# A graph layer on one core: row weights read from PSUM, one-hot work in quarters, and the mixing stage folded into the join

### What is the reference?

```python
xn = layernorm(x)
# attention over the graph: 8 heads of 64
e = leaky_relu(el[src] + er[dst], 0.2)            # el, er: one number per node and head
a = exp(e - max over dst) / max(sum over dst, 1e-16)
gnn = segment_sum(feat_v[src] * a, dst)
# linear attention over all nodes
q_prime, k_prime = elu(q @ R) + 1, elu(k @ R) + 1  # 8 heads of 32
z = (q_prime @ (k_prime.T @ v)) / (q_prime . k_prime.sum() + 1e-6)
mix = z @ W_out + b_out
x = x + gnn + mix
x = x + moe(layernorm(x))                          # 8 experts, top 2
```

### What does the change do?

The mixing stage is taken out as a stage: `x_mix` no longer exists. Its work is done per tile in the join. There SP loads `agg`, the query features `dq` and `x`. PE forms the eight normalisers of a row with `key_cols` (`key_sums`, 8 columns instead of 256), DVE adds 1e-6 to them (in `lowered`) and inverts them together with the eight sums of the graph attention (`inverted`, 16 columns), ACT spreads them over 256 columns (`widened`), PE turns them into the layout of the features (`by_feature`), DVE multiplies (`shared`), PE adds the bias by a bf16 product and multiplies by `g_mat` (`mixed`), and DVE adds the result (`mixed_in`) behind the graph's part (`gathered_in`). The order over tiles is staggered by hand.

In the edge stage ACT writes the exponentials also to a PSUM bank (`weights_ps`), and `step` reads its weights there. The room comes from the local numbers, which are now spread in quarters through one bank in place of halves through two. `turned_hot` is four instructions of 512 columns, behind DVE's steps 4, 7, 10 and 13; `locals_in` stands at the start and behind PE's steps 2, 5 and 8, `expanded` behind 4, 7, 9 and 11. The edge stage waits for `g_out` instead of `mx_out`.

```diff
-BETWEEN = (7, 9, 12, 14)
+LOCALS_AFTER, TURNED_AT, EXPANDED_AFTER = (2, 5, 8), (4, 7, 10, 13), (4, 7, 9, 11)
...
-        local_all = ps[:, LOCAL * D:(LOCAL + 2) * D]
+        local_part = bank[LOCAL]
+        weights_ps = bank[WEIGHTS][:, 0:P].rearrange("p (s i h) -> p s i h", s=U, i=2)
... SP, join
                 sp.dma_start(da[:, j, :], rows(agg, t)).then_inc(s(f"jn_in{j}"), 16)
-                sp.dma_start(dx[:, j, :], rows(x_mix, t)).then_inc(s(f"jn_in{j}"), 16)
+                sp.dma_start(dq[:, j], rows(q_table, t).rearrange("p (c t) -> p c t", c=2)).then_inc(s(f"jn_in{j}"), 16)
+                sp.dma_start(dx[:, j, :], rows(x, t)).then_inc(s(f"jn_in{j}"), 16)
... POOL, ahead of the gathers
+            pool.wait_ge(s("qf_st0"), 16 * (NT // 2 + 1))
+            pool.wait_ge(s("qf_st1"), 16 * (NT // 2))
... ACT
             def weights(c, v):
                 act.wait_ge(s("e_sub"), c + 1)
+                act.activation(weights_ps, score_cols(v), ACT.Exp)
                 act.activation(score_cols(v), score_cols(v), ACT.Exp).then_inc(s("p_exp"), 1)
...
+            def widened(t):
+                act.wait_ge(s("jn_den"), 3 * t + 3)
+                if t >= 2:
+                    act.wait_ge(s("jn_b"), t - 1)
+                act.activation(wide[:, t % 2, :].rearrange("p (h d) -> p h d", d=HD),
+                               r_den[:, t % PLACES, H:2 * H].unsqueeze(2).broadcast_to([P, H, HD]), ACT.Copy).then_inc(s("jn_wide"), 1)
... DVE
             def step(i, v):
                 row_ = halves(vg[:, v * U + i, :], HALF)
-                weighed(row_, row_, row_[:, :, D // 2:]).then_inc(s("step_pv"), 1)
+                weighed(row_, row_, weights_ps[:, i]).then_inc(s("step_pv"), 1)
...
+            for t in range(-2, NT + 1):
+                if 0 <= t < NT:
+                    gathered_in(t)
+                if t + 2 < NT:
+                    lowered(t + 2)
+                if 0 <= t < NT:
+                    mixed_in(t)
+                if t + 2 < NT:
+                    inverted(t + 2)
+                if 0 <= t < NT:
+                    seen(t)
+                if 0 <= t + 1 < NT:
+                    shared(t + 1)
+                if 0 <= t < NT:
+                    spread_of(t)
+                if t >= 1:
+                    normal(t - 1)
... PE
+            def key_sums(t):
+                j = t % PLACES
+                pe.wait_ge(*past(f"jn_in{j}", 48 * (t // PLACES + 1)))
+                if t == 1:
+                    pe.wait_ge(s("jn_den"), 2)
+                if t >= 2:
+                    pe.wait_ge(s("jn_qn"), t - 1)
+                product(bank[5][:, 2 * P:2 * P + H], [(dq[:, j, c, :], key_cols[:, c, :]) for c in range(2)]).then_inc(s("jn_n"), 1)
+
+            def by_feature(t):
+                pe.wait_ge(s("jn_wide"), t + 1)
+                if t + 1 < NT:
+                    pe.wait_ge(s("jn_den"), 3 * t + 5)
+                for c in range(2):
+                    last = product(bank[5][:, c * P:(c + 1) * P], [(wide[:, t % 2, c * P:(c + 1) * P], ident[:])])
+                last.then_inc(s("jn_b"), 1)
+
+            def mixed(t):
+                pe.wait_ge(s("jn_qn"), t + 1)
+                if t == 0:
+                    pe.wait_ge(s("bo_split"), 8)
+                if t >= 2:
+                    pe.wait_ge(s("jn_x"), t - 1)
+                pe.matmul(bank[6 + t % 2], ones_b[:], b_parts[:], start=True, stop=False)
+                product(bank[6 + t % 2], [(qn[:, t % 2, c, :], g_mat[:, c, :]) for c in range(2)], opened=False).then_inc(s("jn_mm"), 1)
...
+            for t in range(-2, NT + 3):
+                if t + 2 < NT:
+                    key_sums(t + 2)
+                if 0 <= t < NT:
+                    mixed(t)
+                if 0 <= t + 1 < NT:
+                    by_feature(t + 1)
+                if 0 <= t - 2 < NT:
+                    turned(t - 2)
+                if 0 <= t - 3 < NT:
+                    logits(t - 3)
```

More of the change, by code:

```diff
@@ L500, in _ @@
             sp.wait_ge(s("tabs_ready2"), 1)
[L502 to L517, removed]
             def tile_store(d):
@@ L1116, in _ @@
                     r_ = slice(b * HD, (b + 1) * HD)
-                    last = dve.tensor_scalar(ks_diag[r_, c, r_], ones[r_, r_], ks_acc[r_, c:c + 1], None, ALU.mult)
+                    last = dve.tensor_copy(key_cols[r_, c, 4 * c + b:4 * c + b + 1], ks_acc[r_, c:c + 1])
             last.then_inc(s("g_in"), 1)
[L1121 to L1139, removed]
             NL = 9
@@ L1273, in chunk @@
                         continue
+                    if i in TURNED_AT and ahead:
+                        turned_hot(c + 2, TURNED_AT.index(i))
                     if i == 0:
@@ L1306, in chunk @@
                         shifted(c + 1, v_next)
-            dve.wait_ge(s("mx_out"), NT)
+            dve.wait_ge(s("g_out"), 2)
             dve.memset(halves(ps[:, DUMMY * D:(DUMMY + 2) * D], D)[:, :, 0:HALF], 0.0).then_inc(s("dummy_set"), 1)
-            turned_hot(0, 0)
-            turned_hot(0, 1)
+            for q in range(U // V):
+                turned_hot(0, q)
             summed_parts(0)
@@ L1325, in _ @@
             shifted(0, 0)
-            turned_hot(1, 0)
-            turned_hot(1, 1)
+            for q in range(U // V):
+                turned_hot(1, q)
             chunks(dve, chunk)
@@ L1401, in _ @@
             dve.wait_ge(s("step_idx"), NCH + 1)
[L1402 to L1407 removed]
+            bias_parts()
+            for t in range(-2, NT + 1):
[14 more added lines that the diff above has]
+                if t >= 1:
                     normal(t - 1)
@@ L1602, in _ @@
             pe.wait_ge(s("g_out"), 2)
-            def mixed(t, slot):
-                pe.wait_ge(s("mx_qn"), t + 1)
-                wait_past(pe, s("mx_out"), t, 2)
-                product(bank[2 + slot], [(qn[slot][:, c, :], g_mat[:, c, :]) for c in range(2)]).then_inc(s("mx_mm"), 1)
-            def mix(t, j, r):
-                slot = j % 2
-                pe.wait_ge(s(f"mx_q{j}"), r * 16 + 16)
-                wait_past(pe, s("mx_n1"), t, 2)
-                for c in range(2):
-                    last = product(bank[slot][:, c * P:(c + 1) * P], [(ks_diag[:, c, :], qf[:, j, c, :])])
-                last.then_inc(s("mx_norm"), 1)
-                if later(t, 1):
-                    mixed(t - 1, 1 - slot)
-            turns(pe, mix, NT, 4)
-            mixed(NT - 1, 0)
             def expanded(c, b, g):
@@ L1719, in chunk @@
                         factors(c + 1)
-                    elif i in BETWEEN and ahead:
-                        expanded(c + 2, k % 2, BETWEEN.index(i))
                 if more:
@@ L1736, in _ @@
             turned_max(0)
-            for h in range(2):
-                locals_in(1, 1, 0, h)
+            for q in range(U // V):
+                locals_in(1, 1, 0, q)
             for g in range(U // V):
```

163 lines of the change are left out of this document (86 added, 77 removed).

### Where does the old version spend its time?

One profiled execution on the slowest core, in us unless ns is written; L12 is line 12 of the kernel. 1 busy time (PEld: TensorE's weight loads), 2 busy tenths in 40 slices (PEclk: granted clock), 3 DMA queues, 4 the chain that ended last, 5 costly groups with the idle time before them and its releaser, 6 DMA issues. The chain is left out here.

```text
span 2935.4 us, 49484 instructions
## 1 busy us (share of the span) xinstructions
PE 2298.1 (78%) x11249; PEld 1705.6 (58%) x11250; DVE 1850.4 (63%) x3950; ACT 1031.9 (35%) x2749; POOL 1416.0 (48%) x1406
## 2 busy tenths in 40 slices
PE   4899999866668888888888888888655439999900
PEld 4677777622246656565656656655555438888800
DVE  4444444358878778777776787777567524444455
ACT  0111111100055445545444455444456413333300
POOL 0000000060047888887887788876047552222266
PEclk9899999879989889889888999988855559999955
DMA  3112222275436666667666667665399924444499
GB/s 137 49 64 72 64 71 72 82 259 169 159 93 184 185 173 188 190 181 198 191 190 193 181 195 203 190 186 168 124 306 208 179 59 146 143 145 147 130 338 370
DMA packets 231062, 482.93 MB, mean 165 GB/s; under 512 B 49540, under 2 KB 75652, under 8 KB 230824
## 3 DMA queue, kind: packets, MB, share of 16 engines
q0 software_dynamic: 85936, 274.85, 33.4%
q1 hardware_dynamic: 134752, 196.94, 22.2%
q10 hardware_dynamic: 10136, 8.39, 0.9%
HBM read 367.68 MB, written 112.37 MB: 164 GB/s over the span
## 5 line engine op out<-in xcount | busy, mean ns | idle before, releaser
L654 POOL DMA_INDIRECT arena<-v_table,idx x832 | 991.4, 1192 | 440.7 <-PE ps L1676 221.1
L1676 PE MATMUL ps<-arena 128*128 128x260 f32 x3328 | 961.8, 436 | 16.6 <-DVE ps L1241 16.4
L1676 PEld LDWEIGHTS ps<-arena 128*128 128x128 f32 x3328 | 664.9, 213 | 177.7 <-DVE arena L1244 38.7
L793 ACT ACTIVATE arena<-ps x832 | 501.9, 603 | 308.5 <-issue 187.4
L1244 DVE TENSOR_TENSOR arena<-arena 128x512 f32<-128x512 f32 x832 | 560.0, 674 | 0.0
L1487 PE MATMUL ps<-arena 128*128 128x24 bf16 (+4 forms) x1994 | 398.9, 330 | 93.1 <-DMA arena<-q_table 78.9
L1487 PEld LDWEIGHTS ps<-arena 128*128 128x128 f32 (+1 forms) x1994 | 268.3, 192 | 225.2 <-issue 92.4
L1492 PE MATMUL ps<-ident,arena 128*128 128x128 f32 x1128 | 213.5, 307 | 176.1 <-DVE arena L1357 118.8
L1492 PEld LDWEIGHTS ps<-ident,arena 128*128 128x128 f32 x1128 | 151.5, 160 | 196.5 <-DVE arena L1357 123.0
L630 POOL TENSOR_SCALAR ag<-ag 128x1 f32<-128x1 f32 x49 | 10.7, 219 | 488.3 <-DVE ag L1029 488.3
L694 POOL DMA_INDIRECT arena<-xn_table,e_idx x105 | 99.2, 945 | 281.1 <-PE ps L1492 261.7
(11 more groups left out here) (263 smaller groups left out, 3434.4 us busy)
## 6 DMA issues: line engine op xcount, KB each, us to landing
y_table<-arena SPq DMA_DIRECT2D x105, 256.0 KB, 2.5
arena<-in_x SPq DMA_DIRECT2D x98, 256.0 KB, 2.8
arena<-v_table,idx POOLq DMA_INDIRECT x832
v_table<-arena SPq DMA_DIRECT2D x49, 260.0 KB, 2.9
agg<-arena SPq DMA_DIRECT2D x49, 260.0 KB, 3.4
arena<-agg SPq DMA_DIRECT2D x49, 260.0 KB, 7.4
x_mix<-arena SPq DMA_DIRECT2D x49, 256.0 KB, 2.7
arena<-x_mix SPq DMA_DIRECT2D x49, 256.0 KB, 11.0
```

What stands on the lines that cost most here:

```text
L654: pool.indirect_dma_start(vg[:, v * U + i, :], None, v_table, bass.IndirectOffsetOnAxis(ap=idx[:, j, i:i + 1], axis=0))\
L793: act.activation(halves(fin[:, bass.ds(room, DH)], HALF), halves(ps[:, bass.ds(room, 2 * D)], D)[:, :, 0:HALF], ACT.Copy).then_inc(s("act_ ...
L1676: return pe.matmul(sums[h], hot[:, i // V, i % V, :], vg[:, b * U + i, h * HALF:(h + 1) * HALF], start=False, stop=(i == U - 1), skip_grou ...
```

### How long did it take before?

| | |
|---|---|
| median of 3 runs | 2937.3 us (2928.68 to 2940.39) |
| profiled execution | 2937.26 us, span 2935.4 us |
| PE busy | 2298.1 us, 78% of the span |
| DVE busy | 1850.4 us, 63% |
| POOL busy | 1416.0 us, 48% |
| ACT busy | 1031.9 us, 35% |
| mean granted TensorE clock | 0.857 |
| DMA | 482.93 MB, mean 165 GB/s |

### What happened to the run time?

The edit saved 7.1% of the run time.

Median 2729.0 us (4 runs, 2715.7 to 2738.8) against 2937.2 for the kernel before on the same chip (4 runs): ratio 0.929, 95% interval 0.925 to 0.934. Forecast 2745, range 2655 to 2880. The profiled execution took 2728.3 us, its span 2726.4.

The account below looks back on a forecast made before the run. Bounds: in the edge stage, POOL's gathers and the VectorE/TensorE loop within a microsecond; in the join, DMA. 2937.3 - 199 (mixing stage) - 94 (edge stage) + 101 (join) = 2745 us, range 2655 to 2880.

Parts of the forecast that it names:

- The mixing stage, -199: Before the edge stage: with the stage gone, only filling the ring remains; `both_ends(0)` moves from 815.2 to 616, -199 us.
- The edge stage, -94: Edge stage: freed gathers and earlier one-hot products bring 51 chunks from 1246 to 1152 us, -94.
- the step sum: Edge chunk without tile change: 5.4 to closed sums, 0.9 to rescaling, 14.0 VectorE work; 20.3 us against 22.07.
- POOL's 24.2 us: Edge stage: time POOL needs for a chunk's 16 gathers, within a microsecond of the VectorE/TensorE loop.
- quarters do nothing: Edge-stage rival: VectorE waits at `rescaled` as long as at `summed_parts`; 2796 us, inside the range, no separate chance.
- gathers are held by something else: Edge-stage rival: the second SBUF input is not the cause, edge stage gains nothing; 2839 us, chance 0.12.
- The join, +101: Join with the mixing work: 7.0 us a tile instead of 5.06, +93, and +8 for a longer lead-in.
- 5.4 to 5.7 us: Join: time a tile's transfers need once `q_table` adds 128 KB, +16 to +33 us in all.
- 35% of the tiles at 9.5 and 65% at 5.6: Join: share of tiles at TensorE's low-clock time against the rest, giving 7.0 us a tile.
- DMA hides the mixing: Join rival: TensorE's clock rises, tiles run at 5.6 us, +34 instead of +101; 2678 us, chance 0.15.
- the clock stays at 0.50: Join rival: TensorE stays at the low clock, 9.5 us a tile, 10.4 with routing; 2865 to 2908, chance 0.13.
- the engines take turns: Join rival: TensorE and VectorE alternate at the low clock, 12.9 us a tile, +382; 3026 us, chance 0.04.

Follow-up runs that it names:

- experiment 4: The kernel before, keeping its mixing stage and old join, with only the edge stage's part of the change: 0.965, -102 us against the kernel before.
- experiments 2 and 3: Changed kernel with one-hot products back behind steps 7, 9, 12, 14 (2: 0.967); the same plus weights read from SBUF (3: 0.974); ratios to the kernel before.
- experiment 1: Changed kernel with the weighing step reading its row weights from SBUF again: 0.954 of the kernel before, +73 us against the changed kernel.
- experiment 6: Changed kernel without the load of `q_table` behind the join's first eight tiles: 0.929 of the kernel before, -1 us against the changed kernel.
- experiment 12: Changed kernel with the bias folded into `g_mat` and join loads one tile earlier: 0.921 of the kernel before, -24 us against the changed kernel.
- 9, 10: Changed kernel with join loads issued one tile earlier (9: 0.922, -22 us) or later (10: 0.948, +55 us) against the stores; ratios to the kernel before.

### Why was the prediction right, and where its reasons were not?

**The mixing stage, -199:** measured -200.4. Not priced: the ring no longer starts full. The edge stage is 10.6 us longer for it (experiment 4), and that stands in the edge term.

**The edge stage, -94:** measured -97.6, the halves within 0.1 us a chunk of the 21.8 and 23.4 forecast, the chunk without a tile change at the 20.3 of the step sum. The signs came: no wait for `er_mm`, one for `acc_shut` instead, gathers at 0.99 (I wrote near 1.05). What was wrong is how the gain was shared out. I read POOL's 24.2 us as a limit beside the loop. But the 24.2 include the 31.0 us in which POOL waited for TensorE; without them it is (786.3 + 166.1) / 655 x 16 = 23.3, and the earlier trace rows has only 12.5 us of waits for a gather in 1246. The loop of VectorE and TensorE was the larger limit: with late products it needs 24.7 by itself (experiments 2 and 3). The gathers lay just under it and capped the gain of the other edit: early products with weights in SBUF bring 51 us, weights in PSUM with late products nothing. In the first half luck came in: I took 21.8 because the gathers would need 21.6. They do not bind, the loop with a full ring runs at 21.3 there (experiment 4, 26 chunks from 813.8 to 1368.5), and the emptier ring, which I had not priced, makes up the rest to 21.7. The rival "quarters do nothing" was priced +51 and cost +112: I had left the tile changes out of its loop. And I left a third of the hold on the gathers because other instructions read SBUF twice; their mean is 987 ns, against 974 beside the mixing stage, so of the hold almost nothing is left.

That gathers are held by something else (0.12) is refuted by experiment 1. It agrees with the rule of the Trainium skill (SBUF — State Buffer, "Who interferes with whom") on at most one SBUF input. The same section's inference, that a tensor-tensor instruction does not block descriptor writing, would have had the gathers go on at the same pace, if writing descriptors is all that they do in SBUF; which part of a gather is held, no run here shows. The 62 cycles that the Trainium skill (VectorE: DVE Perf Modes, "The TRN2 errata") puts on a PSUM source are not there: 669 ns with it, 674 without.

**The join, +101:** measured +80.5 and +10.4. TensorE's 4.7 us a tile at full clock shows as intervals of 4.52, VectorE is not the bound, and the mean granted clock, 0.80, and the share of busy TensorE, 77%, are as forecast. Two things are not. The transfers do not hold every tile to 5.4 to 5.7 us: short tiles run at 4.52, and 11% fewer bytes change nothing that can be told (experiment 6). As a floor under the mean, that term is not refuted: the DMA engines are busy 0.85 x 323.6 = 275 us, 5.7 a tile, and no run with all the transfers went below 6.0 (experiment 12). What keeps the join above it, beside the six routings of some 12 us, is when a load is issued: it follows the stores of earlier tiles on one queue, and one tile more or less of lead moves the join by -28 or +48 us (9, 10). The low clock looks mostly like a consequence: in the timeline shown it sets in behind a wait of 3.48 us, and the 4.52 us tile before it ran at the higher level. "35% of the tiles at 9.5 and 65% at 5.6" gave 7.0 for a measured 6.74, and that is partly luck: 22 tiles took 4.52, below both, and the other 26 took 8.6 in the mean. Of the ten at 9 us or more, six hold a routing; the late loads I had named only in passing ("a late load stops it"). That DMA hides the mixing (0.15), that the clock stays at 0.50 (0.13) and that the engines take turns (0.04) did not happen.

Left open: how much of a load's 10 us is queueing behind other transfers. The 15% that the DMA engines have to spare are a mean; from 1970 to 2020 us they have nothing to spare. Open as well is what the six routings would give if VectorE did them in pieces; that was not tried.

### What carries over to other kernels?

Where two limits lie within a few per cent, price an edit with the other one as it is and as it will be; and build each limit from all its cases, the slow ones too, not from the cleanest stretch. In a stage that waits for its loads, work folded in can cost less than its length (here 91 us for a stage of 200), and work taken out can give back less still (here 34 us for 92 us of matmuls): look first at how early the loads are issued. A VectorE instruction with one operand in PSUM instead of two in SBUF can free another engine's gathers at no cost to itself.

### What did the runs show of the hardware?

Leaving out 1.88 us of matmul a tile let the granted clock of the whole stage fall from 0.80 to 0.50, and made the same 4.52 us interval 4.75. Adding four products a tile whose output is not used brought the clock back to 0.71 and the interval to 3.67.

A gather beside steps with two SBUF inputs takes 1034 ns in the median and up to 2391; beside steps with one in PSUM 949 and up to 1760. The hold falls on some of them, hard, which is why the mean (1172 against 987) tells more of it than the median.
